# ScalarE order in the expert loop, and RMS factors by Newton rounds on VectorE

**Profiler page.** How to read it: one execution, slowest core, us unless ns; L and a number is a source line. 1 busy time by engine, 2 the same in 40 slices (tenths; PEclk the granted TensorE clock), 3 DMA queues, 4 the chain that set the end, 5 groups by cost and what they waited for, 6 DMA issues and landing times.

```text
span 440.4 us, 9471 instructions
## 1 busy us (share of the span) xinstructions
PE 368.1 (84%) x2620; PEld 333.4 (76%) x2620; DVE 285.3 (65%) x1009; ACT 232.0 (53%) x683; POOL 315.4 (72%) x406
## 2 busy tenths in 40 slices
PE   0664878997998999899779999999999999999910
PEld 0563757885887788788569999999999999999900
DVE  5768599877877667465315666658766666677630
ACT  1532843755655255232226767667667676676600
POOL 3969575897798877877773577588677676676780
PEclk9998698998999999999969999999999999999975
DMA  7889999901211233253484244446545444333000
GB/s 208 230 239 350 332 355 339 328 14 73 110 38 39 109 147 128 111 175 147 151 247 102 64 128 128 126 118 173 142 125 140 122 116 126 96 98 82 3 1 0
DMA packets 59019, 63.38 MB, mean 144 GB/s; under 512 B 7698, under 2 KB 53998, under 8 KB 58967
## 3 DMA queue, kind: packets, MB, share of 16 engines
q1 hardware_dynamic: 50088, 44.76, 36.0%
q0 software_dynamic: 7392, 17.80, 11.2%
q10 hardware_dynamic: 1488, 0.22, 0.3%
HBM read 26.79 MB, written 37.71 MB: 146 GB/s over the span
## 4 chain that ended last, share of the span: by engine, by line
PE 43%; POOL 21%; issue 13%; DVE 8%; ACT 7%; DMA 3%; ACTq 2%; SPq 0%; POOLq 0%; DVEq 0%
PE state L1267 12%; POOL slots L401 10%; PE hid L1255 10%; PE ffn L1267 9%; ACT hid_T L670 6%; POOL slots L409 3%; POOL rz L376 2%; PE inp L1096 2%; DMA lam_raw<-n_L_attn_log_lambda_dram 1%; PE inp L1245 1%; PE turn L1245 1%; PE ffn L1160 1%; PE ffn L1123 1%; POOL rows L350 1%; DVE gate L861 1%
## 5 line engine op out<-in xcount | busy, mean ns | idle before, releaser
L478 POOL DMA_INDIRECT out_dram<-rows x91 | 92.5, 1016 | 45.3 <-DVE rows L1044 25.2
L1255 PE MATMUL hid<-x_T,W_pair 128*128 128x128 f32 x728 | 96.0, 275 | 0.0
L1255 PEld LDWEIGHTS hid<-x_T,W_pair 128*128 128x128 f32 x728 | 88.5, 192 | 0.0
L654 ACT ACTIVATE W_pair<-W_all 128x256 f32 x182 | 65.9, 420 | 0.0
L401 POOL DMA_INDIRECT slots<-rows,place_i x52 | 53.4, 1027 | 15.5 <-issue 15.5
L1267 PE MATMUL state<-W_all,hid_T 128*128 x368 | 53.1, 287 | 6.8 <-ACT hid_T L670 6.8
L670 ACT ACTIVATE hid_T<-hid 128x512 f32<-128x512 f32 x91 | 54.1, 595 | 5.9 <-PE hid L1255 5.9
L1267 PEld LDWEIGHTS state<-W_all,hid_T 128*128 128x128 f32 x368 | 44.5, 191 | 15.1 <-issue 15.0
L474 POOL TENSOR_TENSOR rows<-rows 128x128 f32<-128x128 f32 x91 | 43.3, 477 | 15.6 <-ACT rows L674 13.4
L563 ACT ACTIVATE gate<-hid 128x512 f32<-128x512 f32 (+1 forms) x48 | 28.1, 593 | 44.6 <-PE hid L1074 44.5
L1160 PE MATMUL ffn<-w2T,gate 128*128 128x128 f32 x372 | 48.1, 281 | 0.0
(11 more groups left out here) (199 smaller groups left out, 756.4 us busy)
## 6 DMA issues: line engine op xcount, KB each, us to landing
slots<-pad_row SPq DMA_DIRECT2D x7, 2535.0 KB, 24.3
rows<-slots SPq DMA_DIRECT2D x91, 130.0 KB, 2.2
rows<-slots SPq DMA_DIRECT2D x91, 65.0 KB, 2.3
rows<-in_L_attn_x_dram SPq DMA_DIRECT2D x16, 256.0 KB, 10.8
out_dram<-rows POOLq DMA_INDIRECT x91, 2.3
W_all<-in_L_ffn_W_dram SPq DMA_DIRECT2D x2, 512.0 KB, 7.7
W_row<-in_L_ffn_W_dram SPq DMA_DIRECT2D x2, 512.0 KB, 11.1
slots<-rows,place_i POOLq DMA_INDIRECT x64, 3.7
```

The lines of the kernel that those rows point to most:

```text
L478: nc.gpsimd.indirect_dma_start(out_rows, bass.IndirectOffsetOnAxis(ap=row_of(t)[:, TOKEN:TOKEN + 1].bitcast(U32), axis=0), out_of(t), None ...
L654: made = nc.scalar.activation(W1_pair[t % W1_RING][:, k], W1_all[:, bass.ds(of[k], 1), :].rearrange("p o h -> p (o h)"), ACT.Copy)
L1255: made = pe.matmul(wide[t % 4][:, c * P:(c + 1) * P], W[:, c * P:(c + 1) * P], x_T[:, t % 4, :], start=True, stop=True)
```

**Timings so far.**

| What | Value |
|---|---|
| median time, three runs | 442.44 us |
| the profiled execution: time, span | 442.14 us, 440.4 us |
| busy share of the span: PE, DVE, ACT, POOL | 84%, 65%, 53%, 72% |
| chain that ended last, largest parts by line | PE state L1267 12%, POOL slots L401 10%, PE hid L1255 10%, PE ffn L1267 9%, ACT hid_T L670 6%, POOL rz L376 2% |
| ReLU (L670), 91 of them, mean of one | 595 ns |
| second product's wait for ReLU in 228 to 420 us (PE state L1267 <- ACT hid_T L670) | 6.8 us, 43 times |
| the same wait as the weight load shows it (PEld state L1267) | 15.0 us, 44 times |
| VectorE's waits for the two factors (DVE L850 <- POOL rz L376) | 3.41 us and 3.64 us |
| POOL per two tiles in the expert stage (339.07 to 343.29 us) | 4.22 us, 0.95 us of it idle until DVE L1044 and 0.26 us issue |
| ACT per two tiles in the expert stage: idle ahead of the copy of x (L663) | 1.32 us |

**Computes.**

```python
xn = _layernorm(x)
# s: recurrent block
u = _rmsnorm(xn, ssm_norm_w)
Bu = einsum('btd,nd->btn', u, B_w)
h  = lam * h + Bu                        # scan over 512 tokens
x1 = xn + einsum('btn,dn->btd', hs, C_w) + D_skip * u
z  = _rmsnorm(x1, ffn_norm_w)            # x1 / sqrt(mean(x1*x1) + 1e-6)
s  = x1 + (silu(z @ w1.T) * (z @ w3.T)) @ w2.T      # 344 hidden features
# g: two of eight experts, 128 -> 256 -> 128
scores = top2(softmax(xn @ Wg))
g  = silu(sum_e scores[e] * (relu(xn @ W1[e] + b1[e]) @ W2[e] + b2[e]))
out = x + s * g
```

**Modification.** The ReLU of tile t now stands ahead of the copy of x for the next pair in ScalarE's list. The factors of groups 8 to 15 are no longer made on GpSimd: VectorE makes them from a bit-pattern guess and three Newton rounds of three operations each on 128 x 16 values, spread between its other work in iterations 6 and 9. One buffer is new, and one moves in the list of allocations.

```diff
+ROOT_ROUNDS = 3
+ROOT_STEPS = 1 + 3 * ROOT_ROUNDS
+ROOT_GUESS = 1597463007.0
...
         rows = sb("rows", [P, TILES, ROW])
+        W2_all = sb("W2_all", [P, E, HC * D])
         W1_all, W1_row0 = sb("W1_all", [P, E, H]), sb("W1_row0", [P, E, H])
-        W2_all = sb("W2_all", [P, E, HC * D])
...
-        t1, t2 = sb("t1", [P, QT]), sb("t2", [P, QT])
+        t1, t2, newton = sb("t1", [P, QT]), sb("t2", [P, QT]), sb("newton", [P, QT])
...
-                if i == 6:
-                    z_scale_factor(8, 4, POOL_ZS)
-                if i == 9:
-                    z_scale_factor(12, 4, POOL_ZS + 1)
...
-                if t % 2 == 0 and 0 <= t // 2 + 1 and t + 2 < SLOT_TILES:
-                    x_T_copy(t // 2 + 1)
                 if 0 <= t < SLOT_TILES:
                     relu(t)
+                if t % 2 == 0 and t + 2 < SLOT_TILES:
+                    x_T_copy(t // 2 + 1)
                 if t + 2 < SLOT_TILES:
                     W1_pick(t + 2, of[t + 2])
...
+            def root_guess(at, of, step):
+                nc.vector.tensor_scalar(at.bitcast(I32), of.bitcast(I32), -0.5, ROOT_GUESS, ALU.mult, ALU.add).then_inc(step, 1)
+
+            def root_round(at, of, work, step, done):
+                dve.wait_ge(step, done)
+                nc.vector.tensor_tensor(work, at, of, ALU.mult).then_inc(step, 1)
+                dve.wait_ge(step, done + 1)
+                nc.vector.scalar_tensor_tensor(work, work, -0.5, at, ALU.mult, ALU.mult).then_inc(step, 1)
+                dve.wait_ge(step, done + 2)
+                nc.vector.scalar_tensor_tensor(at, work, 1.5, at, ALU.add, ALU.mult).then_inc(step, 1)
+
+            def late_z_guess(k):
+                of = tiles_of(2 + k)
+                dve.wait_ge(squared, 12 + 4 * k)
+                nc.vector.tensor_scalar(msq[:, of], square_of[:, of], 1.0 / D, RMS_EPS, ALU.mult, ALU.add).then_inc(late_step, 1)
+                dve.wait_ge(late_step, (ROOT_STEPS + 1) * k + 1)
+                root_guess(rz[:, of], msq[:, of], late_step)
+
+            def late_z_round(k, r):
+                of = tiles_of(2 + k)
+                root_round(rz[:, of], msq[:, of], newton[:], late_step, (ROOT_STEPS + 1) * k + 2 + 3 * r)
...
             def z_scale(g):
                 of = slice(g * TT, (g + 1) * TT)
-                dve.wait_ge(rz_done, POOL_ZS + (1 if g < 12 else 2))
+                dve.wait_ge(late_step, (ROOT_STEPS + 1) * (1 if g < 12 else 2))
...
+                if i == 6 or i == 9:
+                    late_z_guess(i // 9)
                 gate_value(3 * i + 1)
+                if i == 6 or i == 9:
+                    late_z_round(i // 9, 0)
...
+                if i == 6 or i == 9:
+                    late_z_round(i // 9, 1)
                 gate_value(3 * i + 2)
+                if i == 6 or i == 9:
+                    late_z_round(i // 9, 2)
                 if i >= POOL_ZS - 2 and i + 2 < B:
                     z_scale(i + 2)
```

More of the change, by code:

```diff
@@ L194, in build @@
         bu_t, hs_done, hs_hi_done, hs_lo_done = sem("bu_t"), sem("hs_done"), sem("hs_hi_done"), sem("hs_lo_done")
+        late_step = sem("late_step")
         rank_mm, rank_read, lean_step = sem("rank_mm"), sem("rank_read"), sem("lean_step")
```

**After the run.** Run time went down by 5.6%.

The changed kernel takes 417.59 us (median of four runs, 417.22 to 418.31) against 442.37 us before: the ratio is 0.9438, with a 95% interval of 0.9413 to 0.9462, so 24.8 us are gone. The profiled execution took 417.55 us, its span is 415.8 us.

The account below looks back on a forecast made before the run. The prediction took TensorE to bound the expert stage, with one bubble in every two tiles. It summed 442.4 less 18.5 less 6 to about 418 us, with a range of 412 to 427 us.

Parts of the forecast that it names:

- The bubble in every pair of tiles: Expert stage: ReLU ahead of the copy cuts the 4.20 us period by 0.42 us for about 44 pairs, 18.5 us.
- GpSimd follows: Expert stage: GpSimd needs about 3.35 us a pair and keeps up with TensorE's shortened period.
- The entry to the expert stage: End of first stage: two power operations, 6.2 us in all, leave GpSimd's scatters that the first load awaits; 6 us gained.
- TensorE's end of the first stage: First stage: VectorE loses waits of 3.41 and 3.64 us for GpSimd, so TensorE's end moves forward by about 4 us.
- The strongest way that it named to end on the other side: Expert stage: later copy and pick delay first products, losing 0.6 us in 44 pairs, giving 445 us; chance of slower 0.02.

**Why the prediction held.**

The prediction was 418 us; 417.59 us were measured. The main cause is the order on ScalarE: that edit alone, in the kernel before, gave 424.64 us against 442.29 us, 17.7 of the 24.8 us, and the stage from the second product of tile 0 to that of tile 90 fell from 187.8 to 170.8 us. That prediction and measurement agree to 0.4 us is partly luck: this stage gave 17.1 us where 18.5 were counted, its entry 7.4 us where 6 were counted, and the two misses cancel.

**The bubble in every pair of tiles.** The prediction took 0.42 us for each of about 44 pairs, 18.5 us, from a period of 4.20 us against 3.78 us of products and transposes. The period came down to 3.79 us; the stage came down by 17.1 us. The size was a little off: the trace before shows 43 such waits, which at 0.41 us each make 17.6 us, and the changed kernel has one wait of 0.6 us of its own, for VectorE. The mechanism is shown from two sides. With ReLU ahead of the copy the bubble is gone; with the old order, but the transposes made one tile earlier so that the copy had nothing to wait for, it is gone as well: the stage takes 171.8 us, the kernel 417.08 us. In these traces ScalarE works through its list in order, and an operation that waits holds those behind it, ready or not: with the Newton factors alone and the old order, the first product that a ReLU needed ended at 302.87 us, and the ReLU began at 304.29 us, behind the copy that had waited for the transposes until 304.01 us. The Trainium skill, in "Advanced Engine Details and Errata", section "Sequencer and Instruction Queues", describes an engine's instructions as put in a queue and waiting there for their semaphores; the trace agrees, with the ReLU starting 0.28 us after the copy. The buffer that moved has no visible part in this: ScalarE's order alone, with the old allocation, gives the same stage.

**GpSimd follows.** The prediction said that GpSimd needs about 3.35 us for a pair, and so would not become the next bound at 3.79 us. No row gives this figure: 4.22 us less 0.95 us of idle time is 3.27 us, and behind TensorE's last product GpSimd's stores began 1.70 us apart before the change (422.44, 424.14 and 425.84 us), 3.40 us for a pair. The conclusion holds with either. GpSimd did not become the bound: the last stores still end about as long behind TensorE's last second product as before (418.54 us to the end of the span at 440.4, 21.9 us; now 394.07 to 415.8, 21.7 us).

**The entry to the expert stage.** The prediction took 6.2 us off GpSimd's row of scatters, counted 6, and measured is 7.4 us (second product of tile 0 at 230.72 and at 223.36 us). Each factor put a gap of 3.48 us between two scatters where 0.30 us is usual, 6.4 us for both, and the 52 scatters from 139 us on took 56.5 us in all before and 55.3 us after. The cause that it named, the scatters and the load that waits for them, is shown: with the two power operations put back as spare work the kernel took 425.70 us, 8.1 us more than without them, though VectorE waited for none of it.

**TensorE's end of the first stage, the step that was off.** The prediction had TensorE's own end of the first stage move by about 4 us, because VectorE lost waits of 3.41 and 3.64 us. Less the 2.3 us that it put down for each set of new operations, its own numbers leave 2.45 us, not 4. The last product group of the hidden layer begins at 213.18 instead of 215.48 us, 2.3 us. VectorE's waits were not TensorE's: ahead of the transposes that those multiplications feed TensorE itself stood idle for only 0.91 and 1.16 us before the change (until 153.59 and 185.03 us), since it had products of its own to do meanwhile:

```profile
153.59 0.63 PE L1134 MATMUL turn<-ident,z 128*128 128x128 f32 x4 [0.91 <-DVE z L850]
...
185.03 0.63 PE L1134 MATMUL turn<-ident,z 128*128 128x128 f32 x4 [1.16 <-DVE z L850]
```

The changed kernel's trace shows no wait there. The sum did not suffer, because the loads and not TensorE's end set the entry.

**What the prediction left out.** It counted no clock. The parts do not add up: 17.7 us for the order alone and 9.8 us for the Newton factors alone make 27.5 us, and both together gave 24.8. The traces show part of the difference, at the entry: tile 0 starts at 220.83 us with the Newton factors alone and at 223.36 us with both. Of these 2.5 us the clock that TensorE is granted there makes 1.6 us, as the last section shows; 0.7 us was there before any changed operation ran. What is left of the difference is not shown: the traced execution of the order alone took 426.57 us, 1.9 us more than the median of its runs.

The strongest way that it named to end on the other side, a first product made late by the later copy and pick, did not happen: first products show no wait in the changed kernel's expert stage. The 0.6 us that it would have cost in every pair came from no row.

**What to carry to other kernels.**

In an engine's list, put an operation whose input is ready ahead of one that must wait for the engine it feeds; where the consumer is the bound, compare the start-to-start steps of its operations to find the bubble, since its busy share (84% before) hides it. Making the waited-for input one step earlier does the same as reordering. A long operation on an engine that looks off the path still counts if a queue of transfers behind it sets when the next stage may load: follow the load back to the last transfer that it waits for.

**What the runs showed of the hardware.**

TensorE's clock decided up to 2.4 us between kernels at the same place: the last two groups of 12 products ahead of the expert stage took 2.69 us at a granted clock of 1.00 and, with ScalarE's order alone, 5.12 us (225.33 to 230.45 us) at 0.50 for most of it. In the changed kernel TensorE idled 0.22 and 1.27 us for the loads, and the windows of its trace (us, busy time of PE, PEld, DVE, ACT and POOL, granted clock, DMA share, GB/s) show the clock low while it works again (in windows of half a microsecond it is 0.50 from 217.50 to 220.50 us):

```profile
215.00:217.00 2.00, 0.56 (x2) 0.18 (x2) 0.59 (x1) 1.60 (x5) 1.51 (x2) 1.00 0.89 240
217.00:219.00 2.00, 1.95 (x11) 1.95 (x12) 0.00 (x0) 0.00 (x0) 1.58 (x2) 0.61 1.05 311
219.00:221.00 2.00, 2.00 (x12) 2.00 (x12) 0.43 (x1) 0.00 (x0) 1.29 (x2) 0.54 0.98 279
221.00:223.00 2.00, 2.00 (x21) 2.00 (x20) 0.60 (x2) 0.38 (x1) 1.68 (x2) 1.00 0.76 267
```

With the Newton factors alone (ScalarE's old order) the idle times were 0.21 and 1.11 us, nearly the same, and the clock stayed up:

```profile
215.00:217.00 2.00, 0.89 (x9) 0.86 (x9) 0.00 (x0) 1.51 (x5) 1.61 (x2) 1.00 1.03 317
217.00:219.00 2.00, 2.00 (x21) 2.00 (x19) 0.42 (x1) 0.00 (x0) 1.39 (x3) 1.00 1.02 326
```

The two groups of 12 products there took 4.31 us from start to the next start in the changed kernel (217.22 to 221.53 us) and 2.69 us with the Newton factors alone (216.31 to 219.00 us): 1.6 us. In the kernel before they took 4.57 us (224.33 to 228.90 us), so the change as a whole gained only 0.3 us by the clock. The levels 0.50 and 1.00 are 1.2 and 2.4 GHz; windows between them hold both. The Trainium skill, in "TensorE: Matmul & The Clock Gate", section "Part 1: The HAM clock gate (the "warmup" mystery)", says that the array runs at 1.2 GHz when it has been idle and at 2.4 GHz when it has been busy; the traces agree on the two levels. Why so nearly equal idle times led to both was not settled here; the mean clock of the four runs was 0.954 to 0.956 for the changed kernel, while with the earlier transposes it was 0.953 to 0.963 between runs of one kernel, and there the two runs at 0.960 and 0.963 were also the two shortest (416.27 and 415.90 us, the others 417.88 us).

A power of 128 x 16 values cost GpSimd 2.93 to 2.98 us. On VectorE the same factor from a guess and three rounds is 11 operations of 0.16 to 0.30 us, about 0.2 us apart where they wait for each other.
